# A marker matmul behind the experts' sum, replaced by semaphores on the last matmuls

**Trace summary.** How to read it: one execution, slowest core, us unless ns; L and a number is a source line. 1 busy time by engine, 2 the same in 40 slices (tenths; PEclk the granted TensorE clock), 3 DMA queues, 4 the chain that set the end, 5 groups by cost and what they waited for, 6 DMA issues and landing times.

```text
span 1344.4 us, 39193 instructions
## 1 busy us (share of the span) xinstructions
PE 1148.6 (85%) x14463; PEld 887.1 (66%) x14463; DVE 932.7 (69%) x2190; ACT 698.9 (52%) x1537; POOL 635.4 (47%) x711
## 2 busy tenths in 40 slices
PE   2667478249999999999999999997269999999998
PEld 2666254236777777777777777775258888888887
DVE  4665558756877877877877877878646666666665
ACT  0223102116666666666666666664136666666665
POOL 1344775127788788788778778774200000000000
PEclk9876769559999999999999999999579999999999
DMA  9720121000000000000000000000033333333331
GB/s 143 187 81 22 47 54 30 7 3 6 4 6 6 2 4 4 2 4 4 2 4 4 3 3 4 2 0 1 0 109 106 105 104 104 104 104 107 111 109 59
DMA packets 54049, 59.20 MB, mean 44 GB/s; under 512 B 38848, under 2 KB 46784, under 8 KB 49904
## 3 DMA queue, kind: packets, MB, share of 16 engines
q1 hardware_dynamic: 49616, 46.41, 12.8%
q10 hardware_dynamic: 2336, 7.93, 1.8%
q0 software_dynamic: 2048, 4.20, 1.2%
HBM read 52.78 MB, written 3.56 MB: 42 GB/s over the span
## 4 chain that ended last, share of the span: by engine, by line
PE 70%; DVE 17%; ACT 4%; issue 3%; DMA 2%; POOL 1%; DVEq 0%; SPq 0%; ACTq 0%; POOLq 0%
PE bank L1687 12%; PE bank L1705 11%; PE bank L1529 9%; PE bank L1555 9%; PE bank L1587 5%; PE bank L1543 4%; DVE arena L465 4%; PE bank L1570 2%; ACT arena L1033 2%; DMA arena<-id_table 1%; PE bank L1420 1%; PE bank L1366 1%; PE bank L1616 1%; PE bank L1612 1%; PE bank L1702 1%
## 5 line engine op out<-in xcount | busy, mean ns | idle before, releaser
L1111 ACT ACTIVATE arena<-bank,b_col 128x266 f32<-128x266 f32 x576 | 232.9, 483 | 144.4 <-PE bank L1687 144.3
L597 DVE TENSOR_TENSOR arena<-arena 128x532 f32<-128x532 f32 x256 | 179.1, 709 | 121.4 <-ACT arena L1111 109.4
L1033 ACT ACTIVATE arena<-bank 128x798 f32<-128x798 f32 x192 | 160.6, 837 | 95.7 <-PE bank L1529 94.5
L1529 PE MATMUL bank<-arena 64*128 64x133 f32 x2304 | 180.7, 289 | 10.8 <-ACT arena L1033 10.3
L905 POOL COPY arena<-hn_t 128x133 f32 (+1 forms) x32 | 9.6, 302 | 353.5 <-PE bank L1687 349.3
L1687 PE MATMUL bank<-arena,w_both 64*128 64x133 f32 x2304 | 175.8, 290 | 0.9 <-DVE arena L587 0.9
L1529 PEld LDWEIGHTS bank<-arena 64*128 64x128 f32 x2304 | 146.6, 188 | 33.1 <-ACT arena L1033 15.3
L1705 PE MATMUL bank<-arena,w_s 128*64 128x133 f32 x2304 | 165.3, 283 | 0.0
L1687 PEld LDWEIGHTS bank<-arena,w_both 64*128 64x128 f32 x2304 | 144.7, 189 | 24.5 <-ACT arena L1111 11.5
L465 DVE TENSOR_SCALAR arena<-bank,score_c 128x798 f32<-128x798 f32 (+2 forms) x128 | 103.9, 831 | 76.6 <-PE bank L1555 76.6
L1555 PE MATMUL bank<-arena,mix 64*64 64x399 f32 x1536 | 150.8, 507 | 0.0
(11 more groups left out here) (330 smaller groups left out, 2065.1 us busy)
## 6 DMA issues: line engine op xcount, KB each, us to landing
arena<-gate_table SPq DMA_DIRECT2D x32, 1064.0 KB
arena<-id_table ACTq DMA_DIRECT2D x16, 480.0 KB, 5.4
arena<-hn_t SPq DMA_DIRECT2D x32, 66.5 KB, 1.8
out_dram<-arena SPq DMA_DIRECT2D x64, 32.0 KB
arena<-in_x_dram SPq DMA_DIRECT2D x1, 1344.0 KB, 18.9
arena<-in_x_dram SPq DMA_DIRECT2D x1, 1328.0 KB, 21.8
w_both<-in_L_ffn_W1p_dram SPq DMA_DIRECT2D x2, 512.0 KB
root_table<-arena SPq DMA_DIRECT2D x8, 128.0 KB, 1.9
```

The source lines that it names most:

```text
L597: nc.vector.tensor_tensor(h, h, gates[par][:, e].unsqueeze(1).to_broadcast([P, 2, 2, N]), ALU.mult).then_inc(ev("weighted"), 1)
L1033: nc.scalar.activation(sq[i % 2][(u + i // 2) % 2], psum[:, 0:2, 0:W], ACT.Square).then_inc(ev("sq_done"), 1)
L1111: nc.scalar.activation(hg[e][:, c].rearrange("p (b n) -> p b n", b=2), psum[:, 2 * (e % 3):2 * (e % 3) + 2, c * N:c * N + N], ACT.Gelu, bi ...
L1529: ins = mm(bank[half.start // D][:, x * N:x * N + N], kbd[u][half].rearrange("p s h k -> p (s h k)")[:, lo:lo + P], q[u][half, b, :], star ...
```

**Starting point.**

| | before |
| --- | --- |
| median of 3 runs | 1347.33 us (1346.68 to 1347.71) |
| profiled execution | 1346.16 us, span 1344.4 us |
| TensorE matmuls (PE) | 1148.6 us busy, 85% of the span |
| VectorE (DVE) | 932.7 us busy, 69% |
| ScalarE (ACT) | 698.9 us busy, 52% |
| GpSimd (POOL) | 635.4 us busy, 47% |
| chain that ended last | PE 70%, DVE 17%, ACT 4%, issue 3% |
| of it on L1687 and L1705 | 12% and 11% |

**Computes.**

```python
def _L0_ffn_ref(x, Wr, W1s, b1s, W2s, b2s, W1p, b1p, W2p, b2p):
    B, S, D, F, E, K = (8, 512, 64, 256, 8, 2)
    gelu = lambda t: jax.nn.gelu(t, approximate=False)
    shared = gelu(x @ W1s + b1s) @ W2s + b2s
    rw = jax.nn.softmax(x @ Wr, axis=-1)
    topw, topi = jax.lax.top_k(rw, K)
    topw = topw / jnp.sum(topw, axis=-1, keepdims=True)
    mask = jnp.sum(jax.nn.one_hot(topi, E, dtype=topw.dtype) * topw[..., None], axis=-2)
    h = gelu(jnp.einsum('bsd,edf->bsef', x, W1p) + b1p)
    priv = jnp.einsum('bsef,efd->bsed', h, W2p) + b2p
    routed = jnp.einsum('bsed,bse->bsd', priv, mask)
    return shared + routed
...
    h = h + _L0_ffn_ref(_layernorm(h, axis=-1), ...)
```

**Patch.** The marker is taken out. The last down-projection matmul into the upper half (b = 0) raises `y_mm`; the one into the lower half (b = 1) raises `w2_done`, as it did before, once for each expert. VectorE waits for both ahead of its copies. The DMA queue's wait for `y_mm` stays as it is.

```diff
             if before:
                 dve.wait_ge(ev("y_mm"), s)
+                dve.wait_ge(ev("w2_done"), (EXPERTS + 1) * s)
                 need(dve, ev("y_turned"), s - 1)
                 nc.vector.tensor_scalar(yt_sb, bank[6][:, 0:N], b2s_col[:, :], None, ALU.add)
...
                             for b in range(2):
                                 ins = mm(bank[6][b * D:b * D + D, 0:N], w2_s[:, e, c, :], hg[e][:, c, b * N:b * N + N],
                                          start=False, stop=e == EXPERTS and c == 1)
+                                if e == EXPERTS and c == 1 and b == 0:
+                                    ins.then_inc(ev("y_mm"), 1)
                         ins.then_inc(ev("w2_done"), 1)
-                        if e == EXPERTS:
-
-                            mm(bank[6][:, 2 * N:2 * N + 1], ident[:, :], ones_col[:, :], start=True, stop=True).then_inc(
-                                ev("y_mm"), 1)
```

**Effect.** Faster: a run takes 0.81% less time than it did.

| | before | after |
| --- | --- | --- |
| median of 6 runs each | 1347.09 us (1345.29 to 1347.71) | 1335.72 us (1334.26 to 1338.18) |
| ratio | | 0.9919, 95% interval 0.9906 to 0.9932 |
| profiled execution | 1346.16 us, span 1344.4 us | 1338.18 us, span 1336.4 us |
| TensorE matmuls | 1148.6 us busy, 14463 records | 1140.1 us busy, 14399 records |

The change makes the kernel 11.4 us faster by the medians. The ratio, which goes by the means, gives 10.9 us (9.2 to 12.7 us by the interval). The one profiled execution of after was the slowest of its six runs and shows only 8.0 us less span, so the traces are compared stage by stage.

A forecast was written before the change was run, and what follows sets the result against it. The prediction took TensorE to set the expert stage's pace. Removing the marker would win 0.26 to 0.31 us per pair over 32 pairs, 8.3 to 9.9 us, likeliest 9.3 us, giving 1338.0 us, range 1336.8 to 1341.0.

The forecast's parts named there:

- slot of 0.31 us: On TensorE in the expert stage, removing the marker frees 0.31 us per pair, 9.9 us over 32 pairs.
- 0.18 us stop: TensorE's stop ahead of the marker was forecast to stay, since up-projections directly behind a down-projection show the same stop.
- copies of the sum: VectorE's copies would move about 0.1 us earlier, ending near 1209.82 us, then limited by the weighting.
- the tie: At the transposition, the copies would release TensorE at 1209.86 us, just ahead of the 1209.89 us when it wants it.
- allowance of down to 0.26 us per pair: Low end of the forecast gain per pair in the expert stage, 0.26 to 0.31 us, or 8.3 to 9.9 us total.
- second wait: VectorE's added wait ahead of its copies, which the prediction said may cost some hundredths of a microsecond.
- way to a slower kernel: Second wait holds TensorE at the transposition some 0.4 us per pair, giving about 1350.2 us; chance of slower 0.02.
- term for the stage: Expert stage gain from removing the marker over 32 pairs: 8.3 to 9.9 us, likeliest 9.3 us.

**Why the direction and the mechanism were right and the time fell below the range.**

**The main cause.** The kernel became faster because the marker matmul held a slot of 0.31 us in TensorE's order in each pair, in a stage where TensorE sets the pace. Without it a pair takes 10.62 us instead of 10.93 us, from its first matmul into the bank that holds its sum to that of the next pair, and the stage from its first bias matmul to the end takes 344.3 to 344.6 us instead of 354.2 us: 9.6 to 9.9 us. Only the last of the 32 pairs gave less: there TensorE waits for the copies with and without the marker, and from the start of its last down-projections to the transposition of its sum it took 2.69 us instead of 2.90. TensorE's granted clock was 1.00 from 1000 to 1300 us in all traces, so the clock has no part in it. Two runs show that it was the slot and not the hand-over to VectorE or to the DMA queue. With the copies and the queue released early by the last matmuls but a silent marker still running, the time was that of the kernel before (ratio 1.0001) and the period 10.93 us. With the marker issued twice the period rose by 0.22 us and the time by 6.9 us.

**The 0.18 us stop stays.** The prediction left the stop of 0.18 us ahead of the marker out of the gain, because up-projections behind a down-projection show it too. So it was: the list of waits lost the marker's 32 stops and gained about as many ahead of up-projections (those put down to ScalarE rose from 63 to 94). Had the stop been counted as gain, the forecast gain would have been 5.8 us larger.

**The copies keep up, just.** The prediction worked out that the copies of the sum would come forward by about 0.1 us, because the weighting ahead of them on VectorE (the multiplication of a routed expert by its gates) takes over as what holds them, and that they would release TensorE at the transposition 0.03 us before it was needed. They came forward by 0.16 us (from 0.83 to 0.67 us after the start of the weighting), since the copy starts 0.04 us before the recorded end of the weighting (1204.98 against 1205.02 us in the trace after), and they end 0.12 us before the transposition. In the last pair, where TensorE does wait, it starts 0.06 us after the copies' end and not the 0.04 us of the prediction, so 0.06 us is left. The mechanism was right, but a margin of 0.03 us was finer than its terms were known, and that the tie fell on the good side was in part luck. The full 0.31 us is won in the steady loop, and the allowance of down to 0.26 us per pair was not needed.

**The second wait costs 0.04 us and nothing in time.** With VectorE waiting for one semaphore alone the copy started 0.04 us earlier; the period was 10.62 us either way, and the time 1335.98 us against 1336.20 us with both. The prediction's way to a slower kernel was a second wait that stops TensorE at the transposition for some 0.4 us in each pair; in the steady loop it stopped it for nothing.

**The step that failed: the room left for the rest of the program.** The prediction took 9.3 us, its likeliest gain in the experts' stage, from a median of three runs, which gave 1338.0 us. The low end of its range was 1336.8 us, a gain of 10.5 us. The term for the stage was close: 8.3 to 9.9 us were allowed, and 9.6 to 9.9 us came. Beyond the largest gain of the stage that left 0.6 us for everything else, with no reason given: the rest of the program was taken as fixed. It is not. Six traces reach the first score matmuls of the attention stage between 289.7 and 294.4 us, two traces of the very same program at 292.3 and 294.4 us, and from there to the experts all take the same time within 0.6 us.

The median of six runs came out 11.4 us lower (10.9 us by the ratio), and the interval of 9.2 to 12.7 us holds the 9.6 to 9.9 us of the stage, so no second gain is needed to explain it. A second set, five runs of the change beside 15 of the kernel before on one chip, gave 9.4 us (9.7 us by the ratio, 7.8 to 11.6 us by its interval). The part of the first 11.4 us beyond the stage, some 1.5 us, is thus most likely this variation of the start. That is argued and not shown, since the timed runs of the first set, but for the slowest, left no trace, and the cause of that part stays open. The same variation explains why the profiled pair shows only 8.0 us: the experts' stage won 9.6 us and the stages ahead took 1.6 us longer in that execution (991.8 against 990.2 us).

**What to carry to other kernels.**

Price a small instruction on the pacing engine by the time from its start to the start of the next group, not by its busy time, and check whether the stop ahead of it belongs to it or to any turn at that place. Before counting on the gain, follow the work that it released: here the copies could move up by 0.16 us only, because the instruction ahead of them on their own engine became their limit, and that was just enough. When the expected gain is below one per cent, give the range room for the variation of stages that the change does not touch, and compare stage lengths between traces rather than spans.

**What the runs showed of the hardware that was not expected.**

A matmul of 128x128 weights with a single column (two records in 32-bit floats) held TensorE for 0.31 us, where the 16 records of two down-projections with 133 columns each took 1.06 us (1203.66 to 1204.72 us in the trace of the change, the stop behind them included): it took as long as nearly five of those records, for one column. Behind another of its kind it held TensorE only 0.22 us. The difference, an estimate of 0.09 us from these two numbers, goes with the turn from one shape of weights to another: the down-projection has 128x64, the marker 128x128, the up-projection 64x128, so the marker made two turns out of one. The Trainium skill says on its page TensorEngine Tiling (Array Packing), in Key Properties, that a change of the tiling mode drains TensorE; by that rule a marker of a third shape would cost more than its own work, and the two spacings agree, 0.22 us from one marker to its like and 0.32 us from the second to the up-projection. No run gave the marker another shape, so that the turn is the reason is argued and not shown.

The start of the program varied more than thought: 4.7 us over six traces until the first score matmuls of the attention stage, which is half of what this change wins. In the two traces of the same program the difference of 2.1 us arose in the first 115 us, with a granted clock of 0.83 against 0.89 of full speed between 30 and 60 us in the slower one; why the clock differed stays open.
